# The first batch's projections of an attention and expert-layer kernel, moved into a straight program of their own

## The chip, the core and the metric

The kernel runs on one core of a Trainium2 chip, in one launch. A core has five engines with their own instruction streams: PE (TensorE, matrix products), DVE (VectorE), ACT (ScalarE), POOL (GpSimd) and SP (SyncE, which here only issues DMAs and waits). They order themselves with semaphores. The metric is device time of one launch, in microseconds, as the median of runs.

## The reference

The input x is 16 batches of 1024 tokens of 256 channels. One layer is computed, in float32:

```python
x = x + layernorm(attention(layernorm(x)))
x = x + layernorm(ffn(layernorm(x)))
# attention: q, k, v = lin(x); 16 heads of 16 channels
qk = q @ k.T / sqrt(16) + einsum(q, rel_emb[r - l + 511])   # relative positions, clamped as indices
out = lin_o(softmax(qk) @ v)
# ffn: x @ base_W.T + base_b + shared low-rank product (rank 16)
#      + 6 low-rank experts, the two with the largest gate weights, normalized
```

## The kernel before

The tokens are cut into 128 tiles of 128, eight to a batch (TPB). For a tile of 128 queries the kernel runs 16 groups (NG): four pairs of key blocks (jp, 256 keys each) times four slices of 32 queries. Scores are made key by query in PSUM: `scores` multiplies keys `ks` with queries `qm`, and position windows `tw` with masked queries `rm`, which GpSimd's `mask(i)` makes from the raw queries `raw`, three operations for a slice. Values of float32 precision are carried as two f16 halves, high and low, so that three products stand for one.

The projections of tile n (layer norm, transposition, q, k, v) run one batch ahead of its attention: during the attention of tile t those of tile t + 8 are made, spread over the groups, and stored to DRAM (`qk_s`, `v_s`). From there the queries, keys and values of the next tile or batch are loaded again. For the first batch there is no attention to hide them in. Each engine's `passes` therefore begins with eight tiles that do projections only, the first in straight code and seven in a loop. In them a tile goes: DVE statistics of `xin`; POOL reciprocal root (`rstd`); DVE `normal`; PE transposes into the bank `pw`; ACT copies to `xT`; POOL splits into `xT2`; PE makes q and k into `pw`; ACT copies to `qkf`; PE makes v; ACT copies to `vf`; POOL adds the bias to `qkb`, splits it into `qkh` and `qkl`, and adds the bias of v into `vpad`; SP stores all three.

Ahead of that, SP loads twenty constants, DVE makes the f16 halves of all weights, and the table of relative positions, `tf`, is split into `th` and `tl`, stored to `t_s`, and copied 24 times with shifts to `tw_s`, from which the windows `tw` are loaded. Behind the eight projections SP issues, in this order, the windows, the queries `qm`, the 24 pieces of `raw`, the first keys, and values and keys of all four pairs. SP's queue is strictly in order: a wait in it holds all that follows.

After tiles 0 and 1 all engines run a loop of six tiles at a time (UNROLL), whose body holds all stages. The waits that order the first tile's start are these:

```python
pe.wait_ge(s_tw[jp], t * 16 + 16)              # L821, when a group begins a pair of key blocks
pe.wait_ge(s_ks[jp], batch_of(t) * 96 + 96)    # L822
pe.wait_ge(s_mask, t * NI + k + 1)             # L826, in the first pair
```

## Time and profile before

| | us |
|---|---|
| median of three runs | 6105.82 |
| lowest, highest | 6099.21, 6113.18 |
| the profiled execution's own time | 6094.3 |
| its span, first to last instruction | 6089.5 |
| PE busy in the span | 5848.4 (96%) |
| VectorE, GpSimd, ScalarE busy | 4896.7, 3361.1, 3139.4 |

Times in the views run from the start of the span. In a timeline a row gives a start and the time that one instruction, or a merged run of equal ones, took; SPq is SP's queue of DMA issues, and its time is that of issuing, not of the transfer. Of groups that are merged with "x", all are in the time. The DMA share is that of the packets' time on the core's 16 DMA engines, and it can pass 1 where packets overlap.

### The profile page before, as it was taken

The page shows a single profiled execution, that of the slowest core. Times are in us where ns is not written, and L with a number is a line of the kernel's source. Part 1 is how long each engine was busy: PE and PEld are TensorE (multiplying, and loading weights), DVE is VectorE, ACT ScalarE, POOL GpSimd, SP SyncE. Part 2 cuts the span into 40 slices and gives each one's busy share as a digit, 9 for nine tenths or more (in the row PEclk, how much of TensorE's full clock was granted, in tenths as well). Part 3 has the DMA queues.
Part 4 walks back from the last instruction along what each step waited for, and adds up shares of the span by engine and source line. Part 5 has one row for each costly group of instructions (what it writes and reads, how often), then busy time and mean ns, then how long its engine had stood idle before and what let it go on. Part 6 is the DMA issues. An engine that isn't in the chain of part 4 may idle for free.

```text
span 6089.5 us, 379534 instructions
## 1 busy us (share of the span) xinstructions
PE 5848.4 (96%) x161792; PEld 5428.5 (89%) x161792; DVE 4896.7 (80%) x10161; ACT 3139.4 (52%) x5145; POOL 3361.1 (55%) x5226
## 2 busy tenths in 40 slices
PE   3999999999999999999999999999999999999997
PEld 2999999999899999999999999999999999999896
DVE  2788888888788888888888888888888888888886
ACT  1555555555555555555555555555555555555554
POOL 4455555555555555555555555555555555555555
PEclk6999999999999999999999999999999999999998
DMA  4434343343433334343343433434343343433432
GB/s 109 96 84 111 93 108 88 92 111 86 110 94 96 96 92 112 84 106 100 81 116 93 106 90 95 105 90 112 89 102 94 93 105 89 107 95 86 113 92 52
DMA packets 1461395, 589.60 MB, mean 97 GB/s; under 512 B 1127504, under 2 KB 1425472, under 8 KB 1459696
## 3 DMA queue, kind: packets, MB, share of 16 engines
q1 hardware_dynamic: 1459696, 565.02, 37.5%
q8 instruction: 1302, 21.33, 1.5%
q14 instruction: 397, 3.25, 0.2%
HBM read 476.43 MB, written 89.78 MB: 93 GB/s over the span
## 4 chain that ended last, share of the span: by engine, by line
PE 83%; DVE 9%; issue 5%; DVEq 2%; POOLq 1%; POOL 0%; SPq 0%; ACT 0%; DMA 0%
PE sc L684 21%; PE pw L711 15%; PE sc L701 15%; PE sc L678 14%; PE pm L732 5%; PE pw L732 4%; PE pm L692 4%; PE pw L718 3%; DVE r L982 3%; DVE xn L948 2%; DVE y2n L948 1%; DVEq L993 1%; DVE nmm L994 1%; PE pm L745 1%; DVEq L944 1%
## 5 line engine op out<-in xcount | busy, mean ns | idle before, releaser
L982 DVE TRANSPOSE_TENSOR_REDUCE r<-sc 128x32 f16<-128x1024 f32 x2048 | 2543.3, 1242 | 91.0 <-PE sc L684 71.5
L867 ACT ACTIVATE prob<-sc 128x1024 f32<-128x1024 f32 x2048 | 2098.3, 1025 | 215.6 <-PE sc L701 163.8
L684 PE MATMUL sc<-rm,tw 128*128 128x48 f16 (+1 forms) x49152 | 2152.4, 195 | 34.9 <-issue 34.1
L684 PEld LDWEIGHTS sc<-rm,tw 128*128 128x128 f16 x49152 | 1758.2, 100 | 39.6 <-issue 39.1
L678 PE MATMUL sc<-qm,ks 96*128 96x64 f16 x32768 | 1639.7, 193 | 43.8 <-DMA ks<-qk_s 27.3
L678 PEld LDWEIGHTS sc<-qm,ks 96*128 96x128 f16 x32768 | 1302.2, 98 | 50.2 <-issue 47.5
L701 PE MATMUL sc<-nmm,pick 128*128 128x64 f16 x32768 | 1300.6, 193 | 29.1 <-DVE nmm L994 22.2
L701 PEld LDWEIGHTS sc<-nmm,pick 128*128 128x128 f16 x32768 | 1147.2, 98 | 166.8 <-issue 108.5
L991 DVE TENSOR_REDUCE nm<-pm 16x32 f16<-16x256 f32 x2048 | 837.7, 409 | 563.1 <-PE pm L692 553.2
L711 PE MATMUL pw<-prob,vs 128*32 128x128 f32 x32768 | 1111.2, 276 | 11.0 <-issue 2.1
L711 PEld LDWEIGHTS pw<-prob,vs 128*32 128x32 f32 x32768 | 838.8, 110 | 83.7 <-issue 10.4
L550 POOL TENSOR_TENSOR rm<-raw,mask_r 128x192 f16<-128x192 f16 (+1 forms) x1545 | 887.5, 604 | 33.5 <-DMA raw<-qk_s 21.9
L994 DVE TENSOR_TENSOR nmm<-nm,mask_h 16x64 f16<-16x64 f16 x2048 | 620.9, 303 | 188.9
L859 ACT ACTIVATE ot<-pw 128x512 f32<-128x512 f32 x512 | 305.9, 597 | 585.2 <-PE pw L711 585.2
L692 PE MATMUL pm<-ident,r 128*128 128x128 f16 x4096 | 569.3, 221 | 0.6 <-DVE r L982 0.6
L563 POOL TENSOR_TENSOR oT<-oT,one 128x256 f16<-128x256 f32 x128 | 78.5, 613 | 785.0 <-ACT oT L859 785.0
L859 ACT ACTIVATE nmt<-pm 128x16 f32<-128x16 f32 x512 | 94.3, 184 | 750.1 <-PE pm L745 750.1
L596 POOL TENSOR_TENSOR wp<-parts,wst 128x1088 f32<-128x1088 f32 x128 | 273.8, 2139 | 172.6 <-ACT parts L859 172.6
L557 POOL TENSOR_TENSOR ve<-mv,eps 128x1 f32<-128x1 f32 x521 | 114.9, 221 | 417.6 <-DVE mv L945 417.4
L859 ACT ACTIVATE parts<-pw 128x272 f32<-128x272 f32 x512 | 203.5, 398 | 263.6 <-PE pw L718 256.9
L718 PE MATMUL pw<-ident,ot 128*128 128x128 f32 x2048 | 323.0, 280 | 6.7
L559 POOL TENSOR_TENSOR rs<-ve,mhalf 128x1 f32<-128x1 f32 x521 | 286.7, 550 | 76.7 <-issue 2.8
(128 smaller groups left out, 5636.7 us busy)
## 6 DMA issues: line engine op xcount, KB each, us to landing
raw<-qk_s SPq DMA_DIRECT2D x3096, 64.0 KB, 3.0
tw<-tw_s SPq DMA_DIRECT2D x512, 288.0 KB, 3.7
v_s<-vpad SPq DMA_DIRECT2D x136, 256.0 KB, 3.3
vs<-v_s SPq DMA_DIRECT2D x64, 512.0 KB, 4.3
qm<-qk_s SPq DMA_DIRECT2D x774, 32.0 KB, 2.1
ks<-qk_s SPq DMA_DIRECT2D x384, 64.0 KB, 3.3
xin<-x SPq DMA_DIRECT2D x138, 128.0 KB, 3.6
qk_s<-qkh SPq DMA_DIRECT2D x272, 64.0 KB, 2.9
```

Source lines behind the costliest of these rows:

```text
L550: last = g.tensor_tensor(rm[:, i, :, c * H:(c + n) * H].rearrange("p m (h e) -> p m h e", e=n), src[:, :, :, q:q + n], mask_r[:, c:c + n]. ...
L678: last = mm(bank[:, 2 * h * IW:(2 * h + 2) * IW], ks[:, h, j:j + P], qm[:, qb, 2 * h:2 * h + 2, i * IW:(i + 1) * IW], start=(h == 0), stop ...
L684: last = mm(out3[:, :, OCT * m + q:OCT * m + q + n], tw[:, s, jp, u:u + P], rm[:, i, m, r * H:(r + n) * H].rearrange("p (h e) -> p h e", e=n),
L692: last = mm(p_max[:, c * P:(c + 1) * P], r1[:, c * H:c * H + P], ident16[:, :], start=True, stop=True)
L701: last = mm(pairs[:, :, h, :], pick[:, h, :], nmm[:, :, :], start=False, stop=True, skip_group_check=True)
L711: last = mm(pw[32 * q:32 * q + 32, col * P:(col + 1) * P], vs[:, 2 * jp + c, h, :], prob[:, jp % 2, c, h, :], start=(c == 0), stop=(c == 1))
L732: last = mm(dst, lhs, rhs, start=(m == 0), stop=(m == len(steps) - 1))
L859: return A(dst, src, ACT.Copy)
L867: A(prob[:, jp % 2, :, :, i * IW:(i + 1) * IW], sc[:, 2 * buf:2 * buf + 2, :].rearrange("p c (h i) -> p c h i", i=IW), ACT.Exp).then_inc(s ...
L982: v.tensor_reduce(r1[:, 0:2 * H], sc[:, 2 * buf:2 * buf + 2, :].rearrange("p c (h i) -> p (c h) i", i=IW), axis=AX.X, op=ALU.max, apply_tr ...
L991: v.tensor_reduce(part, p_max[0:H, :].rearrange("h (q i) -> h i q", i=IW), axis=AX.X, op=ALU.max, negate=True).then_inc(s_nmr, 1)
L994: v.tensor_tensor(nmm[0:H, :, :], part.rearrange("h (a i) -> h a i", a=1) .to_broadcast((H, 2, IW)), mask_h[:, :, :], ALU.mult).then_inc(s ...
```

## The change

The eight projections of the first batch leave `passes` and become a program of their own on each engine. It has no loop.

- All eight input tiles are loaded at once into `x_all`, which lies in the probability buffer `prob`; two by SP, six by ACT. Twelve constants that the projections don't need are loaded by ACT's queue and waited for separately (`s_const2`).
- DVE makes statistics and normalizes ahead (`first_stats`, `first_normal`); POOL makes the reciprocal roots of two and then of six tiles in one operation each (`first_rstd`), of variance plus eps.
- PE uses the score banks `sc` in pairs, k % 2: 0 and 1 for transposes, 2 and 3 for q and k, 4 and 5 for v.
- DVE splits transposed tiles straight from PSUM (`first_split`) and adds v's bias (`first_values`). ACT adds the bias of q and k as it copies them, in four pieces. POOL keeps the split of `qkb`, into one of two pairs of buffers.
- ACT makes the high halves of the weights, DVE the low ones (`low`), those of the later layers between the tiles.
- The 24 shifted copies are eight of three times the rows, from a table that holds `th` twice.
- SP stores tile by tile (`first_stores`), with four raw loads of the first queries after each of tiles 1 to 6 and a window after each of 1 to 4. ACT issues the first query loads after its third tile, and the first keys after its fifth. POOL makes the first tile's first three masks before its eighth split, where before it made them after all of the projections.
- In the attention tiles the projections' semaphores are compared with t + 1, where it was n + 1 (n = t + 8). Nothing else of tiles 0 to 129 is changed.

The core of the diff:

```diff
+        x_all = prob[:, 0, 0, :, :].rearrange("p h i -> p (h i)")
+        xp = [x_all[:, k * D:(k + 1) * D] for k in range(TPB)]
...
-            tile(-TPB, 0, att=False, proj=True, a=False, b=False)
-            with eng.Fori(1, TPB) as n:
-                tile(n - TPB, n, att=False, proj=True, a=False, b=False)
...
+            sp.dma_start(x_all[:, 0:2 * D].rearrange("p (c d) -> p c d", d=D),
+                         x[0:2 * P, :].rearrange("(c p) d -> p c d", p=P)).then_inc(s_x0, 16)
+            for dst, src in ((w_q, wqT), (w_k, wkT), (w_v, wvT)):
...
+            sp.wait_ge(s_tsplit, 1)
+            sp.dma_start(t_s[0], th[:, :]).then_inc(s_tst, 16)
+            sp.dma_start(t_s[2], th[:, :]).then_inc(s_tst, 16)
             sp.wait_ge(s_tsplit, 2)
-            sp.dma_start(t_s[0], th[:, :]).then_inc(s_tst, 16)
             sp.dma_start(t_s[1], tl[:, :]).then_inc(s_tst, 16)
-            sp.wait_ge(s_tst, 32)
-            for k in range(RP * OCT):
-                q, part = divmod(k, 3)
-                r = k % OCT * HD
-                sp.dma_start(tw_s[k // OCT, r:r + HD, :],
-                             t_s[SPLIT_ST[part], :, OCT - 1 - q:OCT - 1 - q + NU]).then_inc(s_tws, 16)
-            sp.wait_ge(s_tws, RP * OCT * 16)
+            sp.wait_ge(s_tst, 48)
+            for q in range(OCT):
+                sp.dma_start(tw_s.rearrange("s p u -> (s p) u")[3 * HD * q:3 * HD * (q + 1), :],
+                             t_s.rearrange("k d u -> (k d) u")[:, OCT - 1 - q:OCT - 1 - q + NU]).then_inc(s_tws, 16)
...
-            tile(-1, 0, False, True, False, False)
-            with sp.Fori(1, TPB) as it:
-                tile(-1, it, False, True, False, False)
-            for jp in range(NJP):
-                load_window(0, jp)
+            def first_stores(k):
+                if k:
+                    sp.wait_ge(s_qkst, k * 64)
+                sp.wait_ge(s_qksp, k + 1)
+                for part, src in ((0, first_h[k % 2]), (1, first_l[k % 2])):
+                    for sel in range(2):
+                        sp.dma_start(qk_s[part, sel, 0].rearrange("(c p) t -> p c t", p=P)[:, :, k * P:(k + 1) * P],
+                                     src[:, 2 * sel:2 * sel + 2, :]).then_inc(s_qkst, 16)
+                sp.wait_ge(s_vvp, k + 1)
+                sp.dma_start(v_s[k], vpad[:, :, :].rearrange("p h d -> p (h d)")).then_inc(s_vst, 16)
+            first_stores(0)
+            for k in range(1, TPB):
+                first_stores(k)
+                if k < 7:
+                    load_raw(0, 0, range(4 * k - 4, 4 * k))
+                if k == 1:
+                    sp.wait_ge(s_tws, OCT * 16)
+                if k < 5:
+                    load_window(0, k - 1)
+            sp.wait_ge(s_xn, 1)
+            sp.dma_start(xin[:, :], x[(TPB + 1) * P:(TPB + 2) * P, :]).then_inc(s_x, 16)
+            sp.wait_ge(s_qm, 96)
             sp.wait_ge(s_qkst, TPB * 64)
-            sp.wait_ge(s_cpool, 1)
-            load_queries(0, 0)
-            load_raw(0, 0)
-            load_keys(0, 0)
...
-                    if isinstance(t, int) and t == 0:
-                        pool.wait_ge(s_raw, RP * OCT * 16)
-                        for i in range(NI - 1):
-                            mask(i)
...
+            pool.wait_ge(s_mvp, TPB)
+            first_rstd(2, TPB)
             pool.wait_ge(s_mv0, 1)
             rstd(rs0, mv0, ve0).then_inc(s_rs0, 1)
+            for k in range(TPB):
+                if k == TPB - 1:
+                    pool.wait_ge(s_raw, RP * OCT * 16)
+                    for i in range(NI - 1):
+                        mask(i)
+                pool.wait_ge(s_qkbp, k + 1)
+                if k > 1:
+                    pool.wait_ge(s_qkst, (k - 1) * 64)
+                split([flat(first_h[k % 2][:, :, :]), flat(first_l[k % 2][:, :, :])], flat(qkb[:, :, :]), s_qksp)
             passes(pool, tile)
...
+            def first_products(k):
+                x2 = first_T[k % 2]
+                pe.wait_ge(s_xsp, k + 1)
+                if k > 1:
+                    pe.wait_ge(s_qkbp, k - 1)
+                for m, w in enumerate((w_q2, w_k2)):
+                    for e in range(2):
+                        last = product(sc[:, 2 + k % 2, (2 * m + e) * P:(2 * m + e + 1) * P],
+                                       *both(w, x2, slice(e * P, (e + 1) * P)))
+                last.then_inc(s_qkpp, 1)
+                if k > 1:
+                    pe.wait_ge(s_vvp, k - 1)
+                product(sc[:, 4 + k % 2, 0:D], *both(x2, w_v2)).then_inc(s_vpp, 1)
+            pe.wait_ge(s_cid, 1)
+            first_transpose(0)
+            first_transpose(1)
+            pe.wait_ge(s_cdve, 1)
+            first_products(0)
+            first_products(1)
+            first_transpose(2)
+            first_transpose(3)
+            for k in range(2, TPB):
+                first_products(k)
+                if k + 2 < TPB:
+                    first_transpose(k + 2)
+            pe.wait_ge(s_cpool, 1)
+            pe.wait_ge(s_cdve, 2)
+            pe.wait_ge(s_qkbp, TPB)
+            pe.wait_ge(s_vvp, TPB)
             passes(pe, tile)
...
+            act.dma_start(relf[:, :], relT).then_inc(s_rel, 16)
+            const2(x_all[:, 2 * D:TPB * D].rearrange("p (c d) -> p c d", d=D),
+                   x[2 * P:TPB * P, :].rearrange("(c p) d -> p c d", p=P))
+            const2(xin[:, :], x[TPB * P:(TPB + 1) * P, :])
...
+            act.wait_ge(s_const, N_CONST)
+            copy(w_q2[:, 0, :, :], w_q[:, :, :]).then_inc(s_whi, 1)
+            copy(w_v2[:, 0, :, :], w_v[:, :, :]).then_inc(s_whi, 1)
+            act.wait_ge(s_wk, 1)
+            copy(w_k2[:, 0, :, :], w_k[:, :, :]).then_inc(s_whi, 1)
+            act.wait_ge(s_const2, N_CONST2)
...
+            def first_queries():
+                act.wait_ge(s_cpool, 1)
+                act.wait_ge(s_qkst, 64)
+                for s in range(2):
+                    for k in range(3):
+                        r = (3 * s + k) * HD
+                        src = qk_s[SPLIT[k], 0, 0].rearrange("(h s d) t -> s d h t", s=2, d=HD)
+                        dst = qm[r:r + HD, 0, :, :].rearrange("p (h s) t -> p s h t", s=2)
+                        act.dma_start(dst[:, s, :, :], src[s, :, :, 0:P]).then_inc(s_qm, 16)
+            def first_keys():
+                act.wait_ge(s_qkst, 128)
+                for s in range(2):
+                    for k in range(3):
+                        r = (3 * s + k) * HD
+                        src = qk_s[SPLIT_ST[k], 1, 0].rearrange("(h s d) t -> s d h t", s=2, d=HD)
+                        act.dma_start(ks[r:r + HD, :, 0:2 * P], src[s, :, :, 0:2 * P]).then_inc(s_ks[0], 16)
+            for k in range(TPB):
+                act.wait_ge(s_qkpp, k + 1)
+                if k:
+                    act.wait_ge(s_qksp, k)
+                for e in range(4):
+                    last = A(qkb[:, e, :], sc[:, 2 + k % 2, e * P:(e + 1) * P], ACT.Identity, bias=b_qk[:, e:e + 1])
+                last.then_inc(s_qkbp, 1)
+                if k == 2:
+                    first_queries()
+                if k == 4:
+                    first_keys()
...
+            def first_split(k):
+                x2 = first_T[k % 2]
+                src = sc[:, k % 2, 0:2 * P].rearrange("p (c i) -> p c i", i=P)
+                if k > 1:
+                    dve.wait_ge(s_vpp, k - 1)
+                dve.wait_ge(s_tp, k + 1)
+                v.tensor_copy(x2[:, 0, :, :], src)
+                dve.drain()
+                v.tensor_tensor(x2[:, 1, :, :], src, x2[:, 0, :, :], ALU.subtract).then_inc(s_xsp, 1)
+            def first_values(k):
+                if k:
+                    dve.wait_ge(s_vst, k * 16)
+                dve.wait_ge(s_vpp, k + 1)
+                v.tensor_tensor(vpad[:, :, 0:HD], sc[:, 4 + k % 2, 0:D].rearrange("p (h d) -> p h d", d=HD),
+                                b_v[:, :].rearrange("p (h d) -> p h d", d=HD), ALU.add).then_inc(s_vvp, 1)
...
+            dve.wait_ge(s_x0, 16)
+            first_stats(0)
+            first_stats(1)
...
+            dve.wait_ge(s_const, N_CONST)
+            v.tensor_scalar(w_k[:, :, :], w_k[:, :, :], HD ** -0.5, None, ALU.mult)
+            v.tensor_scalar(b_qk[:, 2:4], b_qk[:, 2:4], HD ** -0.5, None, ALU.mult).then_inc(s_wk, 1)
+            dve.wait_ge(s_rsp, 1)
+            first_normal(0)
+            first_normal(1)
             dve.drain()
             v.tensor_tensor(tl[:, :], tf[:, :], th[:, :], ALU.subtract).then_inc(s_tsplit, 1)
+            low(w_q, w_q2, 1)
+            low(w_v, w_v2, 2)
+            dve.drain()
+            low(w_k, w_k2, 3).then_inc(s_cdve, 1)
+            first_split(0)
+            first_split(1)
+            dve.wait_ge(s_const2, N_CONST2)
+            for k in range(2, TPB):
+                first_stats(k)
+            stats(st0[:, :], mv0[:, :], xin[:, :]).then_inc(s_mv0, 1)
+            dve.wait_ge(s_rsp, 2)
+            first_normal(2)
+            first_normal(3)
+            first_values(0)
+            for k in range(2, TPB):
+                first_split(k)
+                first_values(k - 1)
+                if k + 2 < TPB:
+                    first_normal(k + 2)
+                if k in (3, 4, 5):
+                    low(*((w_o, w_o2), (w_base, w_base2), (w_a, w_a2))[k - 3], k + 1)
+            dve.wait_ge(s_whi, 7)
+            v.tensor_tensor(w_b2[:, 1, :], w_b[:, :], w_b2[:, 0, :], ALU.subtract).then_inc(s_cdve, 1)
+            dve.wait_ge(s_rs0, 1)
+            normal(xn[:, :], xin[:, :], mv0, rs0).then_inc(s_xn, 1)
+            first_values(TPB - 1)
             dve.wait_ge(s_cpool, 1)
```

## Rows read from the trace of the kernel before

**Rows 1.** Windows of the whole span: stretch, busy us, clock, DMA share, GB/s.

```profile
0.00:133.00 133.00, 36.45 (x256) 27.10 (x256) 20.80 (x49) 12.21 (x25) 62.81 (x102) 0.66 0.38 96
...
1000.00:2000.00 1000.00, 977.90 (x27147) 909.59 (x27144) 819.40 (x1698) 525.33 (x862) 559.55 (x868) 0.99 0.40 97
```

**Rows 2.** Waits, 130 to 145 us: us in total, times, longest.

```profile
PE sc L678 <- DMA ks<-qk_s: 27.3, 1, 27.3
POOL rm L550 <- DMA raw<-qk_s: 21.9, 1, 21.9
```

**Rows 3.** Timeline, 100 to 150 us: start, us taken, engine, line, work.

```profile
113.44 2.79 SPq L361 DMA_DIRECT2D qm<-qk_s  x6
116.27 11.72 SPq L352 DMA_DIRECT2D raw<-qk_s  x24
128.03 2.82 SPq L369 DMA_DIRECT2D ks<-qk_s  x6
130.69 6.74 POOL L550 TENSOR_TENSOR rm<-raw,mask_r 128x192 f16<-128x192 f16 x12 [21.93 <-DMA raw<-qk_s]
...
133.22 0.59 PE L678 MATMUL sc<-qm,ks 96*128 96x64 f16 x8 [27.28 <-DMA ks<-qk_s]
...
134.72 4.11 SPq L369 DMA_DIRECT2D ks<-qk_s  x6
...
143.17 0.40 PE L678 MATMUL sc<-qm,ks 96*128 96x64 f16 x8
```

**Rows 4.** Timeline, 0 to 40 us: constants, VectorE, GpSimd.

```profile
13.99 0.43 DVE L943 BATCH_NORM_STATS2 st<-xin 128x6 f32<-128x256 f32 x1 [13.99 <-DMA xin<-x]
...
17.37 0.69 DVE L962 TENSOR_TENSOR w_q<-w_q 128x512 f16<-128x512 f32 x1
...
21.03 0.41 DVE L948 TENSOR_SCALAR xn<-xin,mv,rs 128x256 f32<-128x256 f32 x1
...
24.10 2.29 DVE L976 TENSOR_TENSOR tl<-tf,th 16x2055 f16<-16x2055 f32 x1
24.11 2.75 POOL L563 TENSOR_TENSOR xT<-xT,one 128x256 f16<-128x256 f32 x1 [7.84 <-ACT xT L859]
```

**Rows 5.** Windows of three loading stretches, columns as in rows 1.

```profile
4.00:6.00 2.00, 0.00 (x0) 0.00 (x0) 0.00 (x0) 0.00 (x0) 2.00 (x8) 1.00 0.85 271
111.30:130.90 19.60, 0.00 (x0) 0.00 (x0) 0.00 (x0) 0.00 (x0) 0.21 (x1) 0.50 0.79 178
134.70:138.90 4.20, 3.79 (x85) 3.64 (x83) 2.83 (x4) 0.42 (x2) 3.98 (x7) 0.73 1.11 223
```

**Rows 6.** Timeline, 40 to 60 us: one projection.

```profile
50.86 1.04 POOL L563 TENSOR_TENSOR qkh<-qkb,one 128x512 f16<-128x512 f32 x1 [0.21 <-issue]
...
52.04 1.15 POOL L565 TENSOR_TENSOR qkl<-qkb,qkh 128x512 f16<-128x512 f32 x1
...
55.30 1.46 PE L732 MATMUL pw<-xT,w_q 128*128 128x128 f16 x12 [3.77 <-POOL xT L565]
55.54 0.55 POOL L559 TENSOR_TENSOR rs<-ve,mhalf 128x1 f32<-128x1 f32 x1
```

**Rows 7.** ScalarE groups by shape, 0 to 160 us: busy us, mean ns.

```profile
L859 ACT ACTIVATE qkf<-pw 128x512 f32<-128x512 f32 x9 | 5.4, 598 | 49.5 <-PE pw L732 49.5
L859 ACT ACTIVATE vf<-pw 128x256 f32<-128x256 f32 x9 | 3.5, 384 | 11.5 <-PE pw L732 11.5
...
L859 ACT ACTIVATE nmt<-pm 128x16 f32<-128x16 f32 x2 | 0.4, 184 | 2.8 <-PE pm L745 2.8
```

**Rows 8.** DMA issues, 0 to 160 us: KB each, median us to landing.

```profile
raw<-qk_s SPq DMA_DIRECT2D x45, 64.0 KB, 2.9
v_s<-vpad SPq DMA_DIRECT2D x8, 256.0 KB, 2.0
...
ks<-qk_s SPq DMA_DIRECT2D x24, 64.0 KB, 3.8
```

**Rows 9.** PE's waits, 200 to 6000 us.

```profile
PE sc L684 <- issue: 34.1, 34, 2.4
```

More of the change, by code:

```diff
@@ L271, in sandwich_kernel @@
         s_step = sem("s_step")
-        N_CONST = 20 * 16
+        s_const2 = sem("s_const2")
+        s_rel = sem("s_rel")
+        s_x0 = sem("s_x0")
+        s_cid = sem("s_cid")
+        s_mvp = sem("s_mvp")
+        s_rsp = sem("s_rsp")
+        s_wk = sem("s_wk")
+        s_whi = sem("s_whi")
+        s_xnp = sem("s_xnp")
+        s_tp = sem("s_tp")
+        s_xsp = sem("s_xsp")
+        s_qkpp = sem("s_qkpp")
+        s_qkbp = sem("s_qkbp")
+        s_qksp = sem("s_qksp")
+        s_vpp = sem("s_vpp")
+        s_vvp = sem("s_vvp")
+        N_CONST = 8 * 16
+        N_CONST2 = 12 * 16
+        first_T = [xT2, x1T2]
+        first_h = [qkh, qkh1]
+        first_l = [qkl, qkl1]
         block = ctx.enter_context(nc.Block())
@@ L346, in load_window, with load_raw @@
                              else src[:, :, u:u + TWC]).then_inc(s_tw[jp], 16)
-            def load_raw(b, it):
-                for k in range(RP * OCT):
+            def load_raw(b, it, some=range(RP * OCT)):
+                for k in some:
                     r = k % OCT * HD
@@ L419, in tile @@
                 if proj:
-                    after(s_xn, n + 2)
+                    after(s_xn, t + 2)
                     row = it * P if wrap else (n + 2) * P
@@ L432, in tile @@
                 if proj:
-                    after(s_qks, n + 1)
+                    after(s_qks, t + 1)
                     for part, src in ((0, qkh), (1, qkl)):
@@ L509, in _, with keep, first_rstd @@
             g.memset(ident16[:, :], 1.0)
+            g.memset(mhalf[:, :], -0.5)
+            g.memset(eps[:, :], EPS)
+            g.memset(one[:, :], 1.0)
+            g.memset(vpad[:, :, :], 1.0)
+            pool.drain()
+            def keep(v, op, base, pattern, mult):
+                g.affine_select(out=v, in_=v, compare_op=op, fill=0.0, base=base, pattern=pattern,
+                                channel_multiplier=mult)
+            keep(ident[:, :], ALU.is_equal, 0, [[-1, P]], 1)
+            keep(ident16[:, :], ALU.is_equal, 0, [[-1, P]], 1)
+            pool.drain().then_inc(s_cid, 1)
+            def first_rstd(a, b):
+                v8 = lambda t: t[:, :].rearrange("p (k a) -> p k a", a=1)[:, a:b, :]
+                g.tensor_tensor(v8(vep), mvp[:, a:b, 1:2],
+                                eps[:, :].rearrange("p (k a) -> p k a", a=1).to_broadcast((P, b - a, 1)), ALU.add)
+                pool.drain()
+                g.tensor_tensor(v8(rsp), v8(vep), mhalf[:, :].rearrange("p (k a) -> p k a", a=1)
+                                .to_broadcast((P, b - a, 1)), ALU.pow).then_inc(s_rsp, 1)
+            pool.wait_ge(s_mvp, 2)
+            first_rstd(0, 2)
             g.memset(pick[:, :, :], 0.0)
@@ new lines, in _ @@
+            const2(xin[:, :], x[TPB * P:(TPB + 1) * P, :])
+            const2(w_o[:, :, :], two(woT))
+            const2(w_base[:, :, :], two(baseT))
+            const2(w_a[:, :, 0:R], two(shAT))
+            const2(w_a[:, :, R:NA], two(roAT))
+            const2(w_a[:, :, NA:NH], two(rtT))
+            const2(w_b[0:R, :], shBT)
+            const2(w_b[R:NA, :], roBT)
+            for dst, src in ((b_o, bo), (b_base, base_b), (b_rt, rtb)):
+                const2(dst[:, :], src.rearrange("(a n) -> a n", a=1).to_broadcast((P, src.shape[0])))
@@ new lines, in _ @@
+            assert N_CONST2 == 16 * 12
+            act.wait_ge(s_const, N_CONST)
[4 more added lines that the diff above has]
+            act.wait_ge(s_const2, N_CONST2)
+            for w, w2 in ((w_o, w_o2), (w_base, w_base2), (w_a, w_a2)):
+                copy(w2[:, 0, :, :], w[:, :, :]).then_inc(s_whi, 1)
```

120 lines of the change are left out of this document (52 added, 68 removed).

## The prediction

> **What bounds the kernel now.** I read the windows of the whole span first. A stretch of the steady part has PE busy 977.90 us of 1000, at a granted clock of 0.99; the first 133 us have PE busy 36.45 us, at 0.66 [rows 1]. So the steady loop is bound by PE, the change leaves its instructions alone (only counts that were compared with n are now compared with t), and whatever the prologue gives back comes off the end one for one, unless attention runs differently later. Next the waits around the start of attention: PE sat 27.3 us until the first keys landed, and GpSimd 21.9 us until the last raw queries did [rows 2]. The timeline shows why. After the eighth projection SP issues four windows, six loads of qm, 24 raw loads from 116.27 (11.72 us, 0.49 each) and six key loads from 128.03 (2.82 us, 0.47 each). The first score matmul starts at 133.22; the fifth group, the first that needs the second block of keys, at 143.17 [rows 3]. These two starts are what I follow: the sum is how far the second of them moves.
>
> The projections themselves are a chain over engines: transposition, ScalarE's copy, GpSimd's two split halves, the product, another copy, and again GpSimd, whose two halves of one 128x512 split run from 50.86 to 53.19, 2.3 us [rows 6]. No engine is full there: PE is busy 36 of 133 us, GpSimd 63 [rows 1].
>
> **The change part by part.**
>
> *Constants.* Two queues load at once, in place of one. SP's nine loads hold about 1.15 MB, ScalarE's fourteen about 1.95 MB (sizes from the shapes). Loading reached 271 GB/s [rows 5], so if the queues are served alike SP's share is in when 2.3 MB have moved: 2 us to start and 8.5 us, 10.5 us. Before, the last constant was there at 13.99 [rows 4]. With ScalarE's queue ignored it would be 8; with SP's served last 13.5. I take 10.5.
>
> *VectorE until the first product.* Scaling w_k and b_qk 0.6, two normalizations of 0.41, tl 2.29, three low weight halves of 0.69 [rows 4], with drains 5.9 us: 16.4. A split of a transposed tile from PSUM does not occur before; its bounds are two operations of 0.41 (256 elements) and of 0.69 (512) [rows 4], 0.8 to 1.4 us. I take 0.9, as the tiles have 256: 17.3. The statistics and the table copies ahead of this fit while constants come in.
>
> *The first stored tile.* PE's queries and keys take twice 1.46 us [rows 6]: 20.3. ScalarE now adds the bias in four pieces of 128 columns; between 184 ns at 16 columns and 384 ns at 256 [rows 7] a straight line gives 277, 1.1 us for four: 21.4. But GpSimd is not free: it waits for the statistics of all eight tiles, six of them (0.43 plus half as much for the aggregation, an estimate) after the second split, at 22.1, then forms two sets of reciprocal roots (the power took 0.55 [rows 6]; with the addition before it I take 0.9 each, an estimate): 24.0. Its constants, pick, qm and the masks, run in the gaps before that, so they cost nothing; without that cover they would add what is left of them. The split's 2.3 ends at 26.3.
>
> *SP's loop.* Four stores are issued by 28.2 and land 1.5 to 2 us later (a 256 KB v store took 2.0 [rows 8], these are 64 KB): 29.7. The second tile is ready at the same time: 26.3 plus ScalarE's 1.1 plus the split's 2.3. From here SP issues, for tiles 1 to 4, four stores, one v store, four raw loads and one window, and for 5 and 6 nine of these: 58 transfers. At the raw loads' 0.49 [rows 3] that is 28.4 us: 58.1. The bounds are 0.47 (the keys from 128.03) and 0.685 (the six keys from 134.72 took 4.11 us [rows 3], in a stretch with the DMA share at 1.11 [rows 5]): 57 to 69.4. I take 0.49, because the stretch of 111.3 to 130.9, with the same raw loads and windows, held it at a share of 0.79 [rows 5]. The other engines hide behind SP: ScalarE's addition and GpSimd's split make 3.4 us for a tile against SP's 4.9. ScalarE's six query loads and six key loads have no row on that queue; at SP's 0.47 to 0.685 they are 2.8 to 4.1 us each, of which a split of 2.3 covers most. Adding the rest, 0.5 to 1.8 each time, still leaves the chain ahead of SP by 1.5 us at tile 2 and over 2 after it. The eight wide tw_s copies are issued before the first stores are ready, and their landing is asked for only after 29.7; that hides the old 24.
>
> *What waits for the last raw load.* This is the step that moves the wait rather than ending it. GpSimd does the first three masks before the eighth split, so the eighth stores wait for all 24 raw loads. The last lands 2.9 us after issue [rows 8]: 61.0. Twelve mask operations took 6.74 us [rows 3], so nine take 5.1: 66.1; the first three let PE begin scoring at 63.3 (before: 133.22). Split 2.3: 68.4. SP, which was idle at that wait, issues four stores and v, 2.4: 70.8; v lands 2.0 later: 72.8; the first values and six keys are 0.45 plus 2.8: 76.1; the last of these landed 3.8 after its issue [rows 8], about 79.5. So the fifth group starts at 79.7 instead of 143.17 [rows 3]: 63.5 us earlier. PE has then idled some 6 us. The two first 8-matmul pieces in these rows took 0.59 and 0.40 us, the one at the lower clock and the other at full clock; a few groups at that rate cost at most 1.5 us, which I take off. **The sum is 62 us.**
>
> The profiled execution would go from 6094.3 to 6032. It lay 0.19% under the median of the runs, and the same 62 off the median 6105.82 gives **6044**.
>
> **Two rules beside the rows.** GpSimd's multiplication of 256 columns that began at 24.11 took 2.75 us beside VectorE's tl of 2.29; the split half of twice that width takes 1.04 alone [rows 4, 6]. In the new prologue VectorE normalizes and makes low halves while GpSimd splits. The Trainium skill (SBUF — State Buffer, section Who interferes with whom) says that the two share one pair of ports, and that for some VectorE forms the second to issue is blocked entirely until the first is done; the trace agrees with it at 24.11. By that rule each split would be put off by a VectorE operation, which is the second rival below.
>
> At 134.7 SP's issues slowed from 0.47 to 0.685 us while the DMA share was 1.11 [rows 3, 5]. The Trainium skill (DMA: Bandwidth & Descriptors, section Issuing engines are not separate DMA queues) says that loads issued from several engines run on the same 16 DMA engines, and that only issue time is saved. By it ScalarE's loads and SP's would slow each other, as in the first rival.
>
> **The rivals.**
>
> 1. *The queue fills.* Stores, raw loads, windows, queries and keys together push the DMA engines to saturation, and SP issues at 0.685. For: the stretch at 134.7. Against: the projections and the first loads are now spread over about 32 us, and raw loads with windows alone held 0.49. Price: 11.3 us in the loop, 2.4 in the twelve issues after it: the gain is 48, the time 6058.
>
> 2. *GpSimd's splits become the bound.* Each of a split's two halves waits for an operation of 0.4 to 1.0 us of VectorE, 1.4 a tile: the chain is 4.8 a tile against SP's 4.9, the loop begins 2.8 later and the last split is late too, about 5 us in all: the gain is 57, the time 6049. For: the row at 24.11. Against: in the loop most VectorE operations read PSUM, and there are few per tile.
>
> 3. *The loop's back edge costs more (slower).* In the steady part PE's largest waits are for its own issue, 34.1 us in 34 waits, the longest 2.4 [rows 9]. I read the longest as the return of the loop of six tiles, which happens twenty times. The straight prologue moves the loop's code. Price: it decides from 62/20 = 3.1 us more at each return, over twice the longest now seen; at 4 us the kernel loses 18, at 6124. Against: the body is the same code, and a return is not the prologue's length away.
>
> 4. *No change.* The prologue ends early, but tiles 0 and 1 wait again: SP, still issuing keys at 85, reaches the next tile's 30 query loads 5 us later than before relative to PE. To eat the gain PE would need some 60 us of waits in two tiles; the raw masks for tile 1 are wanted only about 30 us after that. 6106.
>
> **How the numbers follow.** About 0.2%, 12 us, is what a measurement of this kernel can tell from no change (the three runs lie 0.23% apart). Chances: the sum as worked out, 6034 to 6054, 0.58; rival 2, 0.12; rival 1 with its tail of gains of 12 to 48, 0.19; no change 0.05; slower 0.06. Faster is then 0.89, same 0.05, slower 0.06. The low end of the range is the 0.47 pitch, the early constants and no lost clock, 5 to 8 us more gain, and as much for the spread of the runs: 6026. The high end takes rival 1 and 6 us of spread: 6064.
>
> **What would show it.** In the changed kernel's trace: the first qk_s store near 26, the raw loads in six groups of four until about 58, the masks from 61, a PE start near 63 and, plainest, PE waiting for the second block of keys until about 80 with the last stores issued after the masks. Windows of 1000 us in the steady part should keep PE at 977 or so. The prediction is wrong if SP's 58 issues take over 40 us, if SP is waiting on GpSimd's split at each tile, if the fifth group starts after 100, or if the steady windows lose PE time.

## The result, and the profile after

The median goes from 6104.59 us (6099.21 to 6113.18, four runs) to 6023.27 us (6021.22 to 6025.93, four runs): a ratio of 0.9866 [0.9849, 0.9883], 81 us faster where 62 were forecast. A second measurement of the same kernel gave 6020.87 us against 6096.42, 0.9884 [0.9861, 0.9907], 76 us. The profiled execution took 6021.22 us, with a span of 6019.5 us.

The 81 us are not what was forecast and some more. Two steps were wrong, in opposite directions. The prologue gave back some 50 us, not 62, and the steady loop, forecast unchanged, got 20 to 27 us shorter by the two runs on its place below (17 in the one pair of profiled executions).

The windows of the kernel after answer to [rows 1], with the same columns. The second stretch is the eight projections with the first loads in them.

```profile
0.00:72.00 72.00, 28.59 (x269) 24.28 (x270) 29.66 (x66) 13.71 (x40) 37.37 (x56) 0.85 0.63 167
36.00:67.60 31.60, 16.49 (x156) 13.89 (x154) 10.30 (x22) 5.70 (x20) 10.92 (x10) 0.77 0.74 195
1000.00:2000.00 1000.00, 986.15 (x27483) 916.84 (x27484) 822.80 (x1717) 531.46 (x872) 558.42 (x865) 1.00 0.40 100
```

The first row ends where scoring starts, so 133 us have become 71. The third is the surprise: PE is busy 986 us of 1000, where it was 978 [rows 1], although the loop's instructions are the same.

The timeline of the kernel after, by steps of the prediction (start, us taken, engine, line, work):

```profile
12.66 0.75 DVE L1141 TENSOR_SCALAR w_k<-w_k 128x512 f32<-128x512 f32 x1 [4.57 <-DMA b_v<-bv]
...
15.00 3.00 DVE L1147 TENSOR_TENSOR tl<-tf,th 16x2055 f16<-16x2055 f32 x1
...
15.98 3.46 POOL L545 TENSOR_SCALAR_AFFINE_SELECT mask_h<-mask_h 16x32 f16<-16x32 f16 x2
...
20.97 1.44 PE L778 MATMUL sc<-xT,w_q 128*128 128x128 f16 x12 [5.15 <-DVE xT L1112]
...
30.04 0.93 SPq L482 DMA_DIRECT2D qk_s<-qkh  x2
...
33.76 0.89 SPq L482 DMA_DIRECT2D qk_s<-qkh  x2
...
36.41 2.99 SPq L366 DMA_DIRECT2D raw<-qk_s  x4
...
47.96 1.99 SPq L366 DMA_DIRECT2D raw<-qk_s  x4
...
54.03 3.35 SPq L366 DMA_DIRECT2D raw<-qk_s  x4
...
65.60 1.94 SPq L366 DMA_DIRECT2D raw<-qk_s  x4
...
69.48 5.07 POOL L592 TENSOR_TENSOR rm<-raw,mask_r 128x192 f16<-128x192 f16 x9 [8.92 <-DMA raw<-qk_s]
...
71.34 0.59 PE L724 MATMUL sc<-qm,ks 96*128 96x64 f16 x8 [11.39 <-POOL rm L592]
...
76.91 0.91 SPq L482 DMA_DIRECT2D qk_s<-qkh  x2
...
79.62 0.47 SPq L485 DMA_DIRECT2D v_s<-vpad  x1
...
82.30 2.84 SPq L383 DMA_DIRECT2D ks<-qk_s  x6
...
88.45 0.58 PE L724 MATMUL sc<-qm,ks 96*128 96x64 f16 x8 [3.61 <-issue]
```

The first score starts at 71.34 (before: 133.22) and the fifth group at 88.45 (before: 143.17) [rows 3]: 61.9 and 54.7 us earlier. The order is the one forecast: the masks wait for the last raw load, the eighth split follows them, the eighth stores that split, and the fifth group those stores. Following the same two executions on, by the first score of each tile:

| us from the span's start | first score | fifth group | tile 1 | tile 2 | tile 127 | end |
|---|---|---|---|---|---|---|
| before | 133.22 | 143.17 | 175.78 | 220.79 | 5991.64 | 6089.5 |
| after | 71.34 | 88.45 | 125.48 | 170.82 | 5924.60 | 6019.5 |
| earlier by | 61.9 | 54.7 | 50.3 | 50.0 | 67.0 | 70.0 |

The gain falls to 50 us by tile 1, and between tiles 2 and 127, where the forecast had nothing, 17 us come on top. Behind tile 127 it is 3 more; no run looked into those. The 70 us of this pair and the 81 of the medians differ because the profiled execution of before lay 10.3 us under its median and that of after 2.1 under its own; the other 3 us lie outside the spans (4.8 us in before, 1.7 in after).

### The profile page after: what moved, and what is told of

Read it like the earlier page. It is cut to its first block, busy times and chain, and to the rows that moved or that the text cites. A ratio compares the mean times of both kernels' runs of the same rounds, so it can differ in the third digit from the quotient of the medians.

```text
span 6019.5 us, 379099 instructions
## 1 busy us (share of the span) xinstructions
PE 5840.0 (97%) x161792; PEld 5420.6 (90%) x161792; DVE 4880.5 (81%) x10178; ACT 3141.9 (52%) x5160; POOL 3336.0 (55%) x5182
## 4 chain that ended last, share of the span: by engine, by line
PE 82%; DVE 10%; issue 3%; DVEq 3%; POOL 1%; ACT 0%; POOLq 0%; SPq 0%; DMA 0%
PE sc L730 21%; PE pw L757 15%; PE sc L747 15%; PE sc L724 14%; PE pm L778 5%; PE pw L778 4%; DVE r L1179 4%; PE pm L738 4%; PE pw L764 3%; DVEq L1190 2%; DVE xn L1093 1%; DVE y2n L1093 1%; DVE nmm L1191 1%; PE pm L791 1%; DVEq L1089 1%
## 5 line engine op out<-in xcount | busy, mean ns | idle before, releaser
L747 PE MATMUL sc<-nmm,pick 128*128 128x64 f16 x32768 | 1298.9, 193 | 29.5 <-DVE nmm L1191 26.5
L747 PEld LDWEIGHTS sc<-nmm,pick 128*128 128x128 f16 x32768 | 1145.3, 98 | 168.9 <-issue 104.6
L764 PE MATMUL pw<-ident,ot 128*128 128x128 f32 x2048 | 323.3, 281 | 10.5 <-DVE nm L1188 3.1
```

The lines of the kernel that those rows point to most:

```text
L747: last = mm(pairs[:, :, h, :], pick[:, h, :], nmm[:, :, :], start=False, stop=True, skip_group_check=True)
```

## The experiments

All times are medians. The first four ran on one chip, where the kernel before took 6091.36 us; the next four on another (6093.40); the last three on a third (6096.42). Filler means small matmuls of PE into the bank `pm` that nobody reads, put in where PE waits anyway; each is a weight load and a matmul, two instructions.

**Place alone (b_pad132).** The kernel before, with 132 instructions of filler ahead of the first attention tile. The change puts 387 more instructions ahead of PE's loop, 256 and 131; the filler moves the loop by the same, but for one instruction and the 256, which are a whole piece of instructions (see below). That is by the count of instructions; by the stops below the two places differ by five.

```diff
             with eng.Fori(1, TPB) as n:
                 tile(n - TPB, n, att=False, proj=True, a=False, b=False)
+            if eng is nc.tensor:
+                for _ in range(66):
+                    nc.tensor.matmul(pm[:, 0:H], ident16[:, :], ident16[:, 0:H], start=True, stop=True)
             tile(0, TPB, att=True, proj=True, a=False, b=False, ph=0)
```

> The kernel before, with 66 extra small matmuls (132 PE instructions) between its eighth projection and tile 0, where PE idles for 25 us; their result is not read. Theory place: the steady gain of the change comes from where PE's loop lies against the 16 KB pieces in which its instructions are fetched. This filler moves the loop by as many instructions as the change did (131, modulo 256). Then the stall that sat 75 records into each pass goes, the return looks as in the changed kernel, and the time falls by 8 to 30 us from about 6104. Theory other: the steady gain comes from elsewhere (moved buffers, the other engines' code, SP's phase); then the filler changes nothing, within 12 us.

Measured: 6064.80 us, 0.9952 [0.9936, 0.9968], 26.6 us faster with work added and nothing removed. The prologue's marks stay: first score at 133.05, fifth group at 144.11. The gain is in the loop, so the loop's place is worth time by itself.

**Prologue alone (a_pad124).** The kernel after, with 124 instructions of filler, which puts the loop back almost where it was.

```diff
             pe.wait_ge(s_vvp, TPB)
+            for _ in range(62):
+                mm(pm[:, 0:H], ident16[:, :], ident16[:, 0:H], start=True, stop=True)
             passes(pe, tile)
```

> The changed kernel with 62 extra small matmuls (124 PE instructions) just before tile 0, where PE idles for 11 us; their result is not read. Theory place: PE's loop lies again as in the kernel before (modulo 256), the stall some 75 records into each pass is back, and the time rises by 8 to 30 us from 6023; the first score matmul stays at 71 us. Theory other: no change, within 12 us.

Measured: 6043.75 us, 0.9918 [0.9894, 0.9942], 47.6 us faster than before. The filler delays nothing ahead of the loop (first score 69.83, fifth group 86.50), and still the kernel loses 20 to 23 us against after (6023.27, 6020.87). PE's wait from [rows 9] is back. The waits of PE from 200 to 6000 us (us in total, times, longest), first in a_pad124:

```profile
PE sc L730 <- issue: 35.4, 29, 2.6
```

and the same line of the code in the kernel after:

```profile
PE sc L730 <- issue: 1.9, 4, 1.0
```

The two runs together make up the whole: 0.9918 by the prologue times 0.9952 by the place is 0.9870, against 0.9866 and 0.9884 measured.

**Half way (a_pad64).** As a_pad124, with `range(32)`.

> The changed kernel with 32 extra small matmuls (64 PE instructions) just before tile 0. Theory place: a third position, with a stall at a third place of the return; anything from 25 us less (no stall left) to 25 us more, but the place of PE's wait at the return moves. Theory other: no change, within 12 us.

Measured: 6021.92 us, 0.9882 [0.9859, 0.9904], like the kernel after. The stop is seen at two of the 20 returns only, later in the pass (130 instructions in, at most 1.39 us). So it is not that any shift does harm: some places are bad.

**The masks behind the split (late_masks).** The first three masks of tile 0 go behind the eighth split, as the kernel before had them.

```diff
             for k in range(TPB):
-                if k == TPB - 1:
-                    pool.wait_ge(s_raw, RP * OCT * 16)
-                    for i in range(NI - 1):
-                        mask(i)
...
                 split([flat(first_h[k % 2][:, :, :]), flat(first_l[k % 2][:, :, :])], flat(qkb[:, :, :]), s_qksp)
+            pool.wait_ge(s_raw, RP * OCT * 16)
+            for i in range(NI - 1):
+                mask(i)
```

> The changed kernel with GpSimd's first three masks behind its eighth split, not before it. Theory held: the eighth stores, and with them the keys of blocks 2 to 4, were held by the wait for the last raw load; SP then goes on at 67.5 us and not at 76.9, the fifth group starts near 82 and not at 88.4, the first score matmul stays near 71; 5 to 8 us less. Rival: the raw loads and the stores' landings share the same DMA engines, so that SP's earlier issues land no earlier, 0 to 2 us less.

Measured: 6013.23 us, 0.9868 [0.9845, 0.9890]. By medians that is 8 to 10 us under the kernel after (6020.87, 6023.27) and 9 under a_pad64 on the same chip; the ratios to before, whose own median differs by 13 us between the measurements, don't tell them apart. The traces do. The waits of SP's queue from 20 to 130 us show what went, first in the kernel after:

```profile
SPq L479 <- POOL qkl L607: 10.5, 2, 9.3
...
SPq L482 <- POOL qkl L607: 5.1, 1, 5.1
```

and in late_masks:

```profile
SPq L482 <- POOL qkl L607: 5.1, 1, 5.1
...
SPq L479 <- POOL qkl L607: 0.3, 1, 0.3
```

The wait of 9.3 us for the eighth split is gone. In late_masks' timeline the eighth stores go out at once, and the masks start no later:

```profile
67.36 0.91 SPq L482 DMA_DIRECT2D qk_s<-qkh  x2
...
69.20 6.74 POOL L592 TENSOR_TENSOR rm<-raw,mask_r 128x192 f16<-128x192 f16 x12 [5.04 <-DMA raw<-qk_s]
...
71.06 0.58 PE L723 MATMUL sc<-qm,ks 96*128 96x64 f16 x8 [10.59 <-POOL rm L592]
...
72.03 2.83 SPq L383 DMA_DIRECT2D ks<-qk_s  x6
...
81.84 0.40 PE L723 MATMUL sc<-qm,ks 96*128 96x64 f16 x8
```

The fifth group comes at 81.84 instead of 88.45, tile 1 at 115.05 instead of 125.48. The prediction was right that the masks ahead of the split hold the eighth stores; that order costs 10 us at tile 1.

**Raw loads on two queues (raw_split).** late_masks, with half of the raw loads issued by ScalarE's queue after its fourth, sixth and seventh tiles.

```diff
                 if k < 7:
-                    load_raw(0, 0, range(4 * k - 4, 4 * k))
+                    load_raw(0, 0, range(2 * k - 2, 2 * k))
...
+                if k > 2 and k != 4 and k < 7:
+                    first_raw(range(4 * [3, 5, 6].index(k) + 12, 4 * [3, 5, 6].index(k) + 16))
```

> The changed kernel with late masks, and twelve of the 24 first raw loads issued by ScalarE (four after each of its fourth, sixth and seventh tiles) in place of SP. Theory SP: the loop of stores and loads is bound by SP's issues; with 46 for 58 the last raw load is issued near 61.5 and not 67.5, the first score starts near 65.5, and the time is 4 to 7 us under late masks. Rival engines: ScalarE's and GpSimd's chain, or the shared DMA engines, hold the loop just as much; ScalarE's issues then put the splits off, and the time is within 2 us of late masks or above it.

Measured: 6006.83 us, 0.9856 [0.9838, 0.9874]. The first score is at 68.5 and the fifth group at 79.10, 2.5 and 2.7 us earlier than in late_masks; about half of what was expected. The median lies 6 us under late_masks, which was measured on another chip (const_order, on the same chip, took 6013.08), so not all of it is in these marks. With fewer issues SP meets its next bound. Its waits from 20 to 130 us in raw_split:

```profile
SPq L482 <- DMA qk_s<-qkl: 4.1, 3, 2.1
```

In late_masks the same wait for the stores' landing has 1.3 us in 2. So SP's issuing was about half of the bound in the loop, and the landing of its own stores is next.

**Other places (lm_pad32 and lm_pad192).** late_masks with 16 and with 96 filler matmuls, put in as in a_pad124.

> Late masks with 16 extra small matmuls (32 PE instructions) just before tile 0. By the theory of place the piece boundary falls about 162 records into each pass (70 and 130 were seen with 124 and 64 instructions, so 194 with none). Between the two neighbours, 6 us to either side of late masks; a stall in the last group of a pass or near record 162 in the first.

> Late masks with 96 extra small matmuls (192 PE instructions) just before tile 0: the boundary falls 2 records into a pass, so that the loop's start has to be fetched anew at the return. By the theory of place the stall is at the return itself, 1 to 3 us in each pass: 0 to 30 us above late masks. Without that theory: no change.

Measured: 6009.70 us, 0.9859 [0.9838, 0.9880], and 6043.88 us, 0.9911 [0.9893, 0.9928]. The second loses 31 us to late_masks, though fifth group (81.50) and tile 1 (115.06) are the same. 192 instructions are thus the worst place seen, and 32 differ from none by less than this measurement can tell.

**The order of the constants (const_order).** late_masks, with the inputs of the later tiles at the end of ScalarE's queue, behind the constants that it loads; one execution.

```diff
-            const2(x_all[:, 2 * D:TPB * D].rearrange("p (c d) -> p c d", d=D),
-                   x[2 * P:TPB * P, :].rearrange("(c p) d -> p c d", p=P))
-            const2(xin[:, :], x[TPB * P:(TPB + 1) * P, :])
...
                 const2(dst[:, :], src.rearrange("(a n) -> a n", a=1).to_broadcast((P, src.shape[0])))
+            const2(x_all[:, 2 * D:TPB * D].rearrange("p (c d) -> p c d", d=D),
+                   x[2 * P:TPB * P, :].rearrange("(c p) d -> p c d", p=P))
+            const2(xin[:, :], x[TPB * P:(TPB + 1) * P, :])
```

> Late masks with the two large input loads (six tiles and xin) at the end of ScalarE's queue and not at its start; one look at the prologue. Theory bandwidth: SP's constants, which came at 12.7 us, were held up by the 0.9 MB that ScalarE's queue loads beside them; they come near 10, and the first store 1 to 2 us earlier than 30.0. Rival: the bias loads of 4-byte pieces and the broadcast hold them, no change.

Measured: 6013.08 us. SP's constants came at 13.52 us, not earlier than in late_masks (12.38), and the first store went out at 30.47 (30.11). My theory, that these inputs take the bandwidth from SP's constants, falls; the last to land is still `b_v`, SP's ninth load. What holds it up stays open.

**A whole piece (b_pad256).** b_pad132 with `range(128)`, 256 instructions.

> The kernel before with 128 extra small matmuls (256 PE instructions, one fetched piece of 16 KB) where the run with 132 instructions had them. Theory place: a whole piece moves the loop by nothing against the pieces; the stall 75 records into a pass stays, the time stays within 12 us of the kernel before (with 132 instructions it was 27 less). Rival length: it is the filler, or the loop's distance from the start, that helps; then 20 us less or more than that.

Measured: 6094.33 us, 1.0000 [0.9986, 1.0015]. The same filler, twice as much of it, does nothing when it moves the loop by 256 instructions. That rules out that the filler helps by itself (by keeping PE busy, say), and it agrees with a period of 256.

**The kernel after again, and the parts together (after_again, best).** best is raw_split with 16 filler matmuls.

> The changed kernel as it is, on the same chip as the two others. By the products of the runs so far (prologue 0.9918, place 0.9952) its ratio to the kernel before is near 0.987.

> The changed kernel with late masks, twelve raw loads on ScalarE's queue, and 16 extra small matmuls before tile 0. If the three parts add, 10 to 20 us under the changed kernel, near 6003; if the spread of the return hides the last, about 6007.

Measured: after_again 6020.87 us, 0.9884 [0.9861, 0.9907]; best 6008.54 us (6007.72 to 6012.52), 0.9860 [0.9841, 0.9878]. best beats both kernels: 12.3 us under after_again on the same chip. That is the late masks and the split loads; the filler adds nothing that raw_split did not have (6006.83, on another chip).

## Where the loop's 27 us are

PE fetches its instructions by DMA, and the profile counts the packets. The page of the kernel after, DMA queues (packets, MB, share of 16 engines):

```profile
q8 instruction: 1303, 21.35, 1.6%
```

That is 16,384 bytes each, and PE has 161,792 matmuls and as many weight loads on the page, 1264 times 256: a piece holds about 256 instructions. A pass of six tiles has 15,424, which is 60 pieces and 64 over; the loop's code lies at a fixed place, so the piece edges fall at the same instructions in every pass. The PE timeline around a return of the loop (tile 8 begins) in the kernel before:

```profile
495.00 0.40 PE L678 MATMUL sc<-qm,ks 96*128 96x64 f16 x8 [0.54 <-issue]
495.24 0.52 PE L684 MATMUL sc<-rm,tw 128*128 128x48 f16 x12
495.59 0.28 PE L692 MATMUL pm<-ident,r 128*128 128x128 f16 x2
495.71 0.40 PE L678 MATMUL sc<-qm,ks 96*128 96x64 f16 x8
495.94 0.40 PE L684 MATMUL sc<-rm,tw 128*128 128x48 f16 x8
498.77 0.40 PE L684 MATMUL sc<-rm,tw 128*128 128x48 f16 x4 [2.43 <-issue]
```

PE stops in the middle of a run of twelve matmuls for 2.43 us, with nothing to wait for: 8 + 12 + 2 + 8 + 8 matmuls, with their loads 76 instructions, into the body. It stops there at each of the 20 returns, for 0.87 to 2.43 us. In a_pad124:

```profile
442.76 0.40 PE L724 MATMUL sc<-qm,ks 96*128 96x64 f16 x8 [1.09 <-ACT prob L1014]
443.00 0.52 PE L730 MATMUL sc<-rm,tw 128*128 128x48 f16 x12
443.35 0.28 PE L738 MATMUL pm<-ident,r 128*128 128x128 f16 x2
443.47 0.40 PE L724 MATMUL sc<-qm,ks 96*128 96x64 f16 x8
443.70 0.31 PE L730 MATMUL sc<-rm,tw 128*128 128x48 f16 x5
445.20 0.53 PE L730 MATMUL sc<-rm,tw 128*128 128x48 f16 x7 [1.19 <-issue]
```

Here it stops after 35 matmuls, 70 instructions, again at each return (0.64 to 2.56 us). In the packets' records the next piece is asked for only when the loop returns, and PE goes on some 1.5 us after it has landed. In the kernel after, where the edge lies 194 instructions in, PE runs on past the first 75 instructions; there is a stop at the return, ahead of the body's first matmul:

```profile
443.95 0.63 PE L747 MATMUL sc<-nmm,pick 128*128 128x64 f16 x16
446.44 0.48 PE L724 MATMUL sc<-qm,ks 96*128 96x64 f16 x8 [1.86 <-ACT prob L1012]
```

The row names ScalarE's exp, the semaphore that came last; but by the packets' records a piece landed 2.2 us before PE went on (2.1 to 2.3 us at all 20 returns). In lm_pad192 the edge lies 2 instructions in, and this stop is longer:

```profile
437.53 0.63 PE L746 MATMUL sc<-nmm,pick 128*128 128x64 f16 x16
441.83 0.61 PE L723 MATMUL sc<-qm,ks 96*128 96x64 f16 x8 [3.67 <-issue]
```

For the sum I took from each profiled execution the time of every group of 16 in a tile over the median of that group, once for the four groups around the 20 returns (the last of a pass and the first three of the next) and once for the rest of the 20 passes, and PE's busy time from the windows of 200 to 5900 us. The column on 1.2 GHz gives the time in the four groups for which TensorE's granted clock stood at 0.5, and at how many returns:

| kernel | edge, instructions into the body | around returns, us | time at 1.2 GHz there, us (returns) | elsewhere in the passes, us | PE busy of 5700 us | median, us |
|---|---|---|---|---|---|---|
| before | 75 | 49.7 | 30.7 (8) | 38.7 | 5596.01 | 6104.59 |
| b_pad256 | 75 | 54.0 | 34.1 (10) | 34.6 | 5595.80 | 6094.33 |
| b_pad132 | 199 | 43.4 | 17.1 (4) | 17.4 | 5619.07 | 6064.80 |
| a_pad124 | 70 | 55.9 | 37.5 (9) | 38.2 | 5592.65 | 6043.75 |
| a_pad64 | 130 | 25.5 | 6.8 (2) | 52.9 | 5604.80 | 6021.92 |
| after | 194 | 44.3 | 27.3 (6) | 26.5 | 5612.35 | 6023.27 |
| after_again | 194 | 36.4 | 10.2 (3) | 34.8 | 5607.82 | 6020.87 |
| late_masks | 194 | 39.2 | 13.7 (3) | 32.8 | 5608.13 | 6013.23 |
| lm_pad32 | 162 | 23.9 | 3.4 (1) | 37.1 | 5615.80 | 6009.70 |
| lm_pad192 | 2 | 71.1 | 61.4 (14) | 32.5 | 5593.94 | 6043.88 |

(The edge is read from the stop in before, a_pad124 and a_pad64; in the others it is that, less or plus the filler, in steps of 256. In lm_pad32 two returns do stop at 162.) The returns cost most where the edge lies within the first 75 instructions. But between before and b_pad132 they make up only 6 of 27 us. The other 21 are short waits spread over the passes: 36 groups more than 0.4 us late outside the returns in before, 30 in b_pad256, 13 in b_pad132. So that the place of the code costs the time is shown; that all of it goes at the return is not, and one execution each is little to divide it by: two of the same kernel, after and after_again, differ by 8 us in either column.

The short waits are waits for instructions too. The ten kernels have 273 such groups, and in 247 of them PE's longest wait ended 1.1 to 1.75 us after one of its instruction packets had landed; only 13 to 14% of all its matmuls start that soon after a landing. What makes a piece late inside a pass, and why that depends on the place, stays open.

Part of the price at a return is TensorE's clock. In these passes it falls from 2.4 to 1.2 GHz in the groups around the returns and nowhere else, each time beside a stop. Two windows of the kernel before, behind the stop of 2.43 us shown above (PE alone: stretch, busy us and matmuls, clock, DMA share, GB/s):

```profile
499.00:502.00 3.00, 3.00 (x46) 0.50 0.65 175
503.00:506.00 3.00, 3.00 (x103) 1.00 0.32 83
```

In all such stretches of before 15 matmuls start in a us, outside them 27. By that the 30.7 us cost some 14, and the 61.4 us of lm_pad192 some 30, against 7 for the 13.7 of late_masks (estimates from the counts): some 24 of the 31 us by which lm_pad192 is slower. No run holds the clock apart from the stops, and how many returns lose it varies between executions of one kernel, six in after and three in after_again.

The Trainium skill (Runtime: NRT & Kernel Launch, section Instruction fetch mechanics) says that an engine's instructions come in blocks of 16 KiB, 256 instructions, that the cost of crossing a block's edge is mostly hidden, and that a taken branch out of the blocks at hand forces a fetch before execution goes on. The packets of 16,384 bytes, the period of 256 (b_pad256) and the stops at the returns agree with the blocks and the branch; "mostly hidden" does not hold for an edge just behind a branch's target, 1.2 to 2.4 us in the rows above.

## Why the prediction was wrong, point by point

**The steady loop.** The step that failed is "the steady loop is bound by PE, the change leaves its instructions alone [...] and whatever the prologue gives back comes off the end one for one, unless attention runs differently later". The first two clauses hold; the third does not follow, because the time of the same instructions depends on where they lie; the proviso had no term in the sum. Measured in its place: 27 us by b_pad132, 20 by a_pad124. The third rival had the mechanism, "the straight prologue moves the loop's code", but only with the sign that makes the loop slower. The line of [rows 9] that it rested on was a cost already being paid, 34.1 us in 34 waits, which a move could take away; lm_pad192 shows that it could as well have gone up.

**The prologue's sum.** The mechanism was right and the size was not: 62 forecast, 47.6 by a_pad124, 50 at tile 1. By the marks of the first score, 63.3 forecast and 71.34 measured:

- *Constants and the first tile* made 4.1 of the 8.0 us: SP's second tile starts at 33.76, not 29.7. SP's constants were in at 12.66, not 10.5. VectorE's work beside GpSimd's then took longer than forecast: `tl` 3.00 us against 2.29 [rows 4], where it also ran beside GpSimd, and two normalizations 1.51 against 0.82, so that the first product came at 20.97, not 17.3. From there to the first store it was 9.07 us against the forecast 9.0. (The bound of 8 us for the constants does not come out of the figures given with it: 2 us and 1.15 MB at 271 GB/s are 6.2.)
- *SP's 58 issues* made 5.4: 33.8 us, to 67.54, against 28.4 forecast. Two of the six groups of raw loads hold one long issue each (2.99 and 3.35 us for four against some 2.0), 2.3 us; the waits for the stores' landing and a gap at 58.9 are 1.6; the rest is spread over the others.
- *Landing and masks* came 1.4 us quicker than forecast: the last raw load landed 1.9 us after its issue, and the first three masks let PE begin at 71.34, 1.86 us after.

**What waits for the last raw load** was right in each link, all 8 to 9 us late: the masks took 5.07 us (forecast 5.1), the split ended at 76.84 (68.4), the fifth group began at 88.45 (79.7). That SP stands idle there, 9.3 us, was in the text, but it was taken as given; late_masks shows that it is a price of 10 us.

**Behind the fifth group** 4.4 us more were lost until tile 1 (37.0 us against 32.6), where 1.5 were taken off for the clock. The term for the clock was too small: TensorE's granted clock was 0.91 from 88.45 to 125.48 us, where before it was 1.00 over the same work, at most 3.3 us (an estimate, 0.09 of 37.0). One stop is seen there as well: PE does 3 of 16 matmuls of L747 at 98.30 and stands for 1.84 us beside an instruction fetch.

**The bounds of SP's issue.** The 0.685 us from six keys in 4.11 us [rows 3] was read as DMA saturation, since the share was 1.11 [rows 5]. The single issues of the kernel before say otherwise:

```profile
134.72 0.47 SPq L369 DMA_DIRECT2D ks<-qk_s  x1
...
135.23 1.70 SPq L369 DMA_DIRECT2D ks<-qk_s  x1
```

Five of the six took some 0.47 us and one 1.70, and the DMA queues of 134 to 137 us have one instruction packet (packets, MB, share):

```profile
q1 hardware_dynamic: 811, 0.56, 113.0%
q8 instruction: 1, 0.02, 3.3%
```

Over the whole trace of before, each of the 817 SP issues of more than 0.9 us (of 5949; the median is 0.40) has an instruction packet that starts during it or up to 1.6 us ahead, and 24% of the shorter ones have. In the kernel after it is all 777 of 5903, against 25%. It is a coincidence in time without exception; no run took the fetches away, so that they cause it is not shown. The first rival's size (0.58 us an issue, between 0.49 and 0.685) was thus half met, for another reason, and its share as a term was right to keep.

**The second rival** is the third part of the same picture: GpSimd's operations and VectorE's take longer beside each other (the halves of the eight splits are 1.03 to 1.61 us, two of them over 1.4; `tl` and the normalizations are long). It cost at the start, where SP waits 5.1 us for the first split, and not in the loop: there SP is behind. The Trainium skill (SBUF — State Buffer, section Who interferes with whom) says that a VectorE operation with two operands in SBUF contends with one of GpSimd that reads SBUF; `tl` is such a one. It took 3.00 us where it began during GpSimd's select of `pick` (14.63 to 15.86), and 2.29 where it began just ahead of a GpSimd multiplication, which was then the long one (2.75 [rows 4]). The trace agrees with contention, but no row has `tl` alone.

**The numbers.** The prologue came 12 to 14 us short and the place brought 27; 62 − 13 + 27 is 76 (69 with the 20 of a_pad124), and the two measurements are 81 and 76. That the total came so near is luck: two errors of opposite sign. The range was built from the prologue's terms alone, so the place, which no term had, took the time 3 us out at its low end. The signs that the text named for being wrong were there to be read: windows of 1000 us at 986 where it asked for 977, and a fifth group at 88, inside its bound of 100.

## What to carry to other kernels

When code ahead of a long hardware loop changes, the loop's own time can change by half a per cent either way through its place alone: before crediting or blaming the edit, run the old kernel with filler that shifts the loop by as much, and the new one with filler that shifts it back. A line of waits for "issue" at a loop's first instructions is a cost that a shift can remove, or make larger, so it belongs in the range with both signs. On a queue that is strictly in order, look for the one operation that waits for the last of a batch of loads and ask what stands behind it that didn't need to: here three masks ahead of a split were 10 us at the next tile.

## What was not expected of the hardware

- The time of an unchanged loop of 15,424 PE instructions a pass depends on where it begins against the 256-instruction pieces: 6064.80 us with 132 instructions of filler ahead of it, 6094.33 with 256, 6091 to 6105 with none; and 6013.23 against 6043.88 with 192 in the other kernel.
- PE stands at a piece's edge 70 to 76 instructions behind the loop's start at every return, 0.6 to 2.6 us in before and a_pad124; in lm_pad192, with the edge 2 instructions in, it stands 1.6 to 5.0 us at the return itself.
- Beside such stops TensorE's granted clock can fall from 2.4 to 1.2 GHz: at 8 of 20 returns in before, 14 in lm_pad192, one in lm_pad32, and nowhere else in these passes.
- SP's DMA issues are of two kinds, about 0.35 to 0.5 us and 0.9 to 2.4, and every one of the long kind lies beside an instruction fetch (817 of 817, 777 of 777).
